# Row sums of the last attention unit but one placed behind the first maxima of the next attention, and a GpSimd wait on the first split of maxima

**Profiler page.** One profiled execution on the slowest core, in us unless ns is written; L12 is line 12 of the kernel. 1 busy time (PEld: TensorE's weight loads), 2 busy tenths in 40 slices (PEclk: granted clock), 3 DMA queues, 4 the chain that ended last, 5 costly groups with the idle time before them and its releaser, 6 DMA issues.

```text
span 1232.8 us, 17090 instructions
## 1 busy us (share of the span) xinstructions
PE 1116.8 (91%) x6103; PEld 577.9 (47%) x6103; DVE 885.8 (72%) x1735; ACT 880.8 (71%) x1156; POOL 587.4 (48%) x426
## 2 busy tenths in 40 slices
PE   6999999999999999987888888889998899997757
PEld 3344444444444444432333333267775677654445
DVE  6776677766766678747898989646745886766897
ACT  2999999999989998992576767755653777654412
POOL 2877777777767777694355446003341200000023
PEclk9999999999999999986899999999998999999868
DMA  7200000000000000020000000000001000000000
GB/s 173 71 1 1 1 1 1 1 1 1 1 1 1 1 1 1 1 70 1 18 1 1 1 1 1 2 1 1 1 1 65 1 1 2 1 1 1 1 9 26
DMA packets 25695, 14.24 MB, mean 12 GB/s; under 512 B 14622, under 2 KB 24588, under 8 KB 25484
## 3 DMA queue, kind: packets, MB, share of 16 engines
q1 hardware_dynamic: 25612, 13.15, 4.0%
HBM read 12.09 MB, written 1.05 MB: 11 GB/s over the span
## 4 chain that ended last, share of the span: by engine, by line
PE 36%; POOL 27%; DVE 18%; issue 16%; ACT 3%; DMA 0%; POOLq 0%; DVEq 0%; ACTq 0%
DVE ARENA L1178 6%; POOL ARENA L2799 6%; POOL ARENA L2797 5%; POOL ARENA L2793 5%; PE PS L1049 5%; POOL ARENA L2823 3%; POOL WQ L2810 3%; PE PS L919 3%; PE PS L1433 3%; PE PS L1023 2%; PE PS L1457 2%; PE PS L1424 2%; PE PS L851 2%; PE PS L867 2%; POOL WQ L2806 2%
## 5 line engine op out<-in xcount | busy, mean ns | idle before, releaser
L2649 DVE TENSOR_SCALAR ARENA<-PS,ARENA 128x512 f32<-128x512 f32 x256 | 171.4, 742 | 49.0 <-PE PS L2286 48.6
L1178 DVE TENSOR_REDUCE ARENA<-PS 128x1 f32<-128x512 f32 x256 | 160.8, 682 | 28.1 <-PE PS L867 27.5
L1094 ACT ACTIVATE ARENA<-PS 128x1024 f32<-128x1024 f32 x128 | 128.8, 1025 | 61.7 <-PE PS L905 61.4
L2467 ACT ACTIVATE ARENA<-ARENA 128x2048 f32<-128x2048 f32 x64 | 121.9, 1911 | 46.4 <-DVE ARENA L2649 45.8
L2286 PE MATMUL PS<-ARENA 64*128 64x512 f32 x512 | 135.9, 628 | 0.0
L2474 ACT ACTIVATE ARENA<-ARENA,consts_sb 128x2048 f32<-128x2048 f32 x64 | 124.7, 1995 | 0.4
L2296 PE MATMUL PS<-ARENA 128*64 128x512 f32 x512 | 118.9, 607 | 1.3 <-issue 1.3
L2480 ACT ACTIVATE ARENA<-ARENA 128x2048 f32<-128x2048 f32 x64 | 118.4, 1898 | 0.0
L1359 POOL TENSOR_TENSOR ARENA<-ARENA 128x512 f32<-128x512 f32 x32 | 40.7, 1271 | 119.8 <-DVE ARENA L1317 119.3
L867 PE MATMUL PS<-ARENA 32*128 32x512 bf16 x256 | 73.5, 414 | 24.9 <-DVE ARENA L1178 19.9
L2625 DVE TENSOR_SCALAR ARENA<-PS 128x512 f32<-128x512 f32 x32 | 22.1, 691 | 96.3 <-PE PS L2261 96.3
(11 more groups left out here) (313 smaller groups left out, 2590.1 us busy)
## 6 DMA issues: line engine op xcount, KB each, us to landing
ARENA<-in_window_bias_dram SPq DMA_DIRECT2D x1, 1536.0 KB, 6.6
WKVG<-in_L_attn_W_in_dram SPq DMA_DIRECT2D x3, 384.0 KB, 6.3
X<-in_x_dram SPq DMA_DIRECT2D x4, 256.0 KB, 3.6
W<-in_L_ffn_w_dram SPq DMA_DIRECT2D x1, 1024.0 KB
out_dram<-X SPq DMA_DIRECT2D x4, 256.0 KB, 2.3
BV<-in_L_attn_b_in_dram SPq DMA_DIRECT2D x1, 512.0 KB, 6.4
Wout<-in_L_attn_W_out_dram SPq DMA_DIRECT2D x1, 512.0 KB, 4.7
WQ<-in_L_attn_wq_dram SPq DMA_DIRECT2D x1, 512.0 KB, 3.3
```

The source lines that it names most:

```text
L1094: act.activation(PT[m % PT_SLOTS], bank(("cP", m)), ACT.Exp, scale=0.5).then_inc(sem("c_exp"), 1)
L1178: dve.tensor_reduce(NMX[:, w % 2, t, h:h + 1], bank(("cS", n, j)), AX.X, ALU.max, negate=True).then_inc(sem("c_max"), 1)
L2467: act.activation(chunk(u, half), chunk(u, half), ACT.Sqrt).then_inc(sem("rooted"), 1)
L2649: dve.tensor_scalar(D[:, u % 2, kt, hd, :], bank(("S", u, c)), K2[:, u % 2, kt, hd:hd + 1], 1e-30, ALU.add, ALU.max).then_inc(sem("guarded ...
```

**Old kernel.**

| what | before |
|---|---|
| device time, median of 3 runs (lowest, highest) | 1237.36 us (1235.56, 1240.9) |
| time of the profiled execution | 1234.58 us |
| its span | 1232.8 us |
| busy: TensorE, VectorE, ScalarE, GpSimd | 1116.8, 885.8, 880.8, 587.4 us |
| mean granted TensorE clock over the span | 0.959 |
| granted clock, 547 to 566 us and 574 to 600 us | 0.59 and 0.63 |
| TensorE busy, 566 to 574 us | 1.85 of 8.00 us |

**Reference program.**

```python
# first attention: distances, weights 1/(d^2+...), normalised by their sum, gated
d2 = q2[..., :, None] + k2[..., None, :] - 2.0 * qk
...
# 16-head attention inside the ffn block
Q = (hs @ q_w + q_b).reshape(B, S, H, HD).transpose(0, 2, 1, 3)
K = (hs @ k_w + k_b).reshape(B, S, H, KPH).transpose(0, 2, 1, 3)
V = (hs @ v_w + v_b).reshape(B, S, H, KPH).transpose(0, 2, 1, 3)
scores = jnp.einsum('bhsk,bhtk->bhst', Q[..., :KPH], K) / math.sqrt(KPH)
attn = jax.nn.softmax(scores, axis=-1)
ao = jnp.einsum('bhst,bhtv->bhsv', attn, V)
```

**Patch.** The row sums of unit 30 are no longer issued in unit 31's round, ahead of unit 29's output product, but behind the two score blocks of step 0 of stage C (both in TensorE's program and in the order in which PSUM banks are handed out). GpSimd waits, ahead of its fill of `VC1` (L2849), until the first window's maxima are split; its third `stack` comes behind that fill.

```diff
-TAIL = {"scores2": 1, "values0": 2, "gated30": 5,  "sums31": 6, ...
+TAIL = {"sums30": 0, "scores2": 1, "values0": 2, "gated30": 5,  "sums31": 6, ...
...
             jobs += weighted_values_job(u - 1, "PV" if u + 1 < UNITS else "cV4")
-            jobs += row_sums_job(u - 1, "A" if u + 1 < UNITS else "cP")
+            if u + 1 < UNITS:
+                jobs += row_sums_job(u - 1, "A")
...
+        if n == TAIL["sums30"]:
+            jobs += row_sums_job(UNITS - 2, "cP")
...
                     weighted_values(u - 1)
-                    row_sums(u - 1)
+                    if u + 1 < UNITS:
+                        row_sums(u - 1)
...
             def tail(n):
+                if n == TAIL["sums30"]:
+                    row_sums(UNITS - 2)
...
                 scale_gates(u)
+            pool.wait_ge(sem("c_tmx"), 1)
             full(pool, ("RS", UNITS - 1))
             for t in (VC1,):
                 pool.memset(t, 0.0).then_inc(sem("c_init"), 1)
```

More of the change, by code:

```diff
@@ L133, in first_norm @@
     return b if 1 <= b < B else None
-TAIL = {"scores2": 1, "values0": 2, "gated30": 5,  "sums31": 6, "logits2": 12, "gated31": 13, "out2": 14, "add2": 15,
+TAIL = {"sums30": 0, "scores2": 1, "values0": 2, "gated30": 5,  "sums31": 6, "logits2": 12, "gated31": 13, "out2": 14, "add2": 15,
         "pieces": 15, "rstd22": 16, "add3": 16, "rstd13": 18, "normal22": 18, "turn22": 19, "normal13": 20, "turn13": 21,
```

**Estimate beforehand.** The prediction took the span there to be bound by TensorE and VectorE waiting for each other, not one full engine. Gains of 1.9 + 4.5 = 6.4 us from 1237.4 gave 1230.8 us, 8 times in 10 between 1225.5 and 1235.5.

**After the run.** New time over old: 0.9962, so close to no change.

| what | before | after |
|---|---|---|
| device time, median of 20 runs (lowest, highest) | 1240.24 us (1235.56, 1243.85) | 1235.49 us (1229.14, 1241.44) |
| ratio after to before, 95% interval | | 0.9962 (0.9947 to 0.9978) |
| time of the profiled execution | 1234.58 us | 1234.61 us |
| its span | 1232.8 us | 1232.8 us |
| mean granted TensorE clock | 0.959 | 0.960 |

The change makes the kernel 0.38% faster, 4.7 us, which is within half a per cent. The ratios here are taken over all runs of both kernels and differ by up to 0.2% from the quotient of the two medians, as the times of one kernel spread by 1%. The two profiled executions have the same span, so the comparison has to be made stretch by stretch.

The account below looks back on a forecast made before the run.

Parts of the forecast that it names:

- Moving the row sums takes 1.9 us off the way to stage C: Before stage C: TensorE no longer idles 1.90 us for GpSimd's last addition, so stage C is about 1.9 us earlier.
- The first split is slow because GpSimd's fill and third stack hold VectorE: First split of maxima: with GpSimd waiting, it falls from 6.4 us to about 1.9 us, 4.5 us less.
- The late fill and third stack cost nothing: After the first split: their results are wanted eight steps and more later, so their delay is off the path.
- The base is 1237.4 us: Whole kernel before the change: the time from which the forecast gain of 6.4 us was taken.
- The 6.4 us shift the rest of stage C unchanged: Rest of stage C: bound by the same exchange between engines, it starts earlier by the full sum, 6.4 us.
- The strongest way to the other side: Clock falls elsewhere, stays low about 20 us longer, stretches matmuls by some 8 us; time 1239 us; no own chance given.
- The extra gain from a shorter low-clock stretch: Where the granted clock is 0.63: less idling may shorten that stretch; no size given, range widened on the fast side.

**Why the prediction was right in its mechanisms and too large at the end.**

Forecast was 1230.8 us, with 55% on faster by over 0.5%; measured were 1235.49 us against 1240.24 us before, 4.7 us or 0.38% less. In what follows a split is VectorE's four small operations behind each eight steps of the 16-head attention; there are 16 of them.

The main cause of the measured gain is that VectorE's small operations of the first split no longer run beside GpSimd's fill and the stacking operations behind it. With GpSimd's wait alone the split fell from 6.4 to 1.83 us and the stretch from the first to the second split from 21.26 us (21.26 to 21.28 in four traces without the wait) to 17.11 us (in three with it): 4.15 us. The times alone wouldn't show it: with the wait alone the ratio to the kernel before was 0.9977 (0.9953 to 1.0000), with the row sums moved alone 0.9993 (0.9966 to 1.0020).

- *Moving the row sums takes 1.9 us off the way to stage C, as TensorE no longer idles for GpSimd's last addition.* Right. At a granted clock of 0.81 to 0.83, the stretch from that addition to the first split took 20.26 and 20.32 us with the sums at the old place and 18.41 to 18.53 us at the new one (four traces): 1.7 to 1.9 us.
- *The first split is slow because GpSimd's fill and third stack hold VectorE; the wait brings it from 6.4 to 1.9 us, 4.5 us less.* The mechanism is right and the term slightly large: 4.6 us less for the split, of which 4.15 us reach the next one. With the fill let through and only the stack held back, the split took 3.58 us, so both hold VectorE. The Trainium skill, "SBUF — State Buffer", section "SBUF: two separate sides", says that GpSimd shares a pair of SBUF ports with VectorE under an exclusive lock. VectorE needs the pair for an operation in a two-port mode, and for one with two SBUF inputs against a GpSimd operation that reads SBUF; whichever starts first holds it for the whole instruction and the other blocks. The traces agree: in the kernel before the cast (one input) ends with the 1.80 us fill, and the last subtraction (two inputs), 2.19 us instead of 0.23, with GpSimd's 2.12 us subtraction, which started 0.01 us ahead of it.
- *The late fill and third stack cost nothing.* Right as far as the traces go. The fill starts 1.9 us behind the start of the first split instead of 1.0, but the stretch from split 3 to split 4 is 15.13 us before and after, from the first split to the fifth no engine of the changed kernel was seen waiting for GpSimd, and the later stretches that are longer by over 0.1 us all show a lower clock and an unchanged VectorE busy time.
- *The base is 1237.4 us.* That median of 3 runs was low; 20 runs gave 1240.24. It made the absolute time come out nearer than the difference, by luck: from the true base the forecast is 9.4 us less, twice what was measured.
- *The 6.4 us shift the rest of stage C unchanged, and if anything the clock gives more.* This step failed. About 6.0 us (1.8 + 4.15) arrive at the second split at an equal clock; 4.7 us were measured in the first set of runs, and with the changed kernel timed again the ratio was 0.9971 (0.9952 to 0.9989), some 3.6 us. About 2 us are given back behind the second split, in stretches where the granted clock is lower: from the fourth split to the sixth the four traces with a wait of GpSimd take 31.3 to 32.7 us, the four without one 29.2 to 30.6, 2.1 us less on average. The step put this at nothing.
- *The strongest way to the other side: the clock falls at another place and stays low about 20 us longer, for some 8 us.* It came in part. The clock did fall at another place, and it cost about 2 us there; it did not stay low longer over the whole, as the mean clock was 0.958 before and 0.959 after (means of 29 and 32 runs).

From the second to the sixteenth split the two traces of the changed kernel take 206.0 and 206.2 us, the three of the kernel before 202.0, 203.3 and 207.0. So not all of the difference is the change: the clock of one and the same kernel moves this stretch by 5 us from run to run, and the intervals of the two sets of times reach from 0.9947 to 0.9989, with the full 6.0 us (0.9952) inside the first and at the edge of the second. What the change does to the clock shows only between the fourth split and the sixth.

Why the low clock falls there once GpSimd waits stays open. One reading, which no run isolates: in the kernel before, TensorE at low clock costs nothing between the first and the second split, as it waits for VectorE there (21.26 to 21.28 us at clocks of 0.57 to 0.64). That stretch is now 4.15 us shorter and hides less of the low clock, while the mean clock over the span hardly moved, so more of it falls on matmuls that the next engine waits for. The extra gain from a shorter low-clock stretch, towards which the range was widened, wasn't there: the clock from the first split to the second was 0.64 in both traces after and 0.57 to 0.64 before.

That the first trace of the kernel before and the first of the changed kernel had the same span, 1232.8 us, was chance. In its trace the changed kernel had lost 1.5 us ahead of the changed place (the addition ended at 545.68 instead of 544.18 us), gained 8.7 us up to the third split, of which 2.7 us are more than the two moves give at an equal clock, and lost 4.4 us up to the sixteenth and 2.8 us behind it.

**What to carry to other kernels.**

When a tiny VectorE operation on SBUF takes ten times its median and ends with a GpSimd operation, look at what GpSimd does there that nobody needs soon, and let it wait until the short chain is over. Such a wait cost nothing here on the engine that waits, as nothing needed its work soon. But a shorter stretch can move a low clock to a place where it costs: here about 2 of 6 us. The gain is read from the stretch between two fixed events in both traces, not from the spans. Where the granted clock moves the span by several us from run to run, take the base from many runs, and compare stretches at the same clock.

**What the runs showed of the hardware.**

- A GpSimd fill, which only writes SBUF, holds a VectorE cast of 16 elements a partition just as GpSimd's operations that also read it do: the cast beside the scaling of the gates takes 1.12 us, and 2.85 us, up to the fill's end, where the fill follows; alone it takes 0.20 us. VectorE's reductions of PSUM beside GpSimd's work were not slowed: 2.47 us for four beside the stack, 1.29 us for two with GpSimd idle.
- The span of one kernel moves by 1% from run to run, largely with the granted clock: among 20 runs of the changed kernel a mean clock of 0.964 went with a span of 1228.0 us and 0.955 with 1239.7. The mean clock doesn't say all, as 0.959 went with 1227.3 and with 1234.3 us.
- The stretches of low clock can repeat to 0.1 us between two runs of one kernel (17.00 us and 17.00 us from split 4 to 5 after the change), and differ by over 2 us between two runs of another (20.32 and 22.56 us from GpSimd's last addition to the first split, before the change).
